# Two attention layers and two feed-forward layers on 8 cores: the setup stage merged into the first attention, its load order changed, and the key and query parts laid by transfers within SBUF

## What was changed

`stage_setup0` is gone. Its loads, splits and tables move into the first attention, each with a semaphore of its own; raw weights and small tables stand in buffers that later take the feed-forward weights. SyncE issues x, `ident`, wq, bq and the mask first, and ScalarE's queue ctxT, wk, bk, wv and the tables. In group 0 the pieces go keys, rows, queries, values, and VectorE makes the lowest parts. Stacks are laid band by band from the parts in SBUF. The 16 select rows of `ks` come from DRAM. The feed-forward weights are loaded in batch 1, and their scales taken at batches 3, 6 and 10 (before 0, 6, 10).

```diff
+def lay_stack(eng, tile, parts, order, laid):
+    row = 0
+    for first, n in order:
+        for a in range(first, first + n):
+            for m in range(C):
+                at = row * DK + m * DK // C
+                eng.dma_start(tile[at:at + DK // C, :, :], parts[:, a, m, :]).then_inc(laid, 16)
+            row += 1
...
+    FIRST_ORDER = (K0, K1, X0, X1, Q0, Q1, V0, V1)
+    kind = lambda j: (j // PIECES, FIRST_ORDER[j] if j < PIECES else j % PIECES)
-        W_SCALES, W_START, W_STEPS = (0, 6, 10), 1, 4 * 4 * len(w_names)
+        W_SCALES, W_START, W_STEPS = (3, 6, 10), 4, 4 * 4 * len(w_names)
...
-                    if i == X1 and g < NG:
-                        sp.wait_ge(lo_ready, 2 * g + 1)
-                        store_parts("k0", kp, g, k_stored)
                     if i == Q1 and g < NG:
-                        load_parts("k0", ks, K_ORDER, g, k_stored, ks_loaded)
-                    if i == K1 + 1 and g > 0:
-                        sp.wait_ge(lo_ready, 2 * g)
-                        store_parts("q0", qp, g - 1, q_stored)
-                    if i == K1 + 2 and g > 0:
-                        load_parts("q0", qs, Q_ORDER, g - 1, q_stored, qs_loaded)
+                        lay_parts(ks, kp, K_ORDER, g, 0, ks_laid)
+                    if i == K1 + 2 and g > 1:
+                        lay_parts(qs, qp, Q_ORDER, g - 1, 1, qs_laid)
...
+                sp.dma_start(x[0][:, :, :], ap["x"][0:G, :, :].rearrange("b q d -> q b d")).then_inc(x_here, 16)
+                sp.dma_start(keep["ident"][:, :], ap["ident"]).then_inc(ident_here, 16)
+                load_weight(sp, "wq")
+                sp.dma_start(keep["bq"][:, :], ap["bq"]).then_inc(b_here["bq"], 16)
+                sp.dma_start(keep["mask"][:, :], ap["mask"]).then_inc(mask_here, 16)
                 load_c(1)
                 load_x(1)
-                sp.dma_start(dram["line"], keep["line"][:, :]).then_inc(line_stored, 16)
+                lay_parts(ks, kp, K_ORDER, 0, 0, ks_laid)
                 sp.wait_ge(mask_neg, 1)
                 sp.dma_start(dram["mask_row"][:, :], pads[:, :]).then_inc(mask_stored, 16)
-                for g in range(2, XSLOTS):
-                    load_x(g)
+                for u in range(2):
+                    sp.dma_start(ks[u][STACK:ROWS, :, :].bitcast(U16), ap["select_bits"]).then_inc(select_here, 16)
+                lay_parts(qs, qp, Q_ORDER, 0, 1, qs_laid)
+                load_x(2)
+                load_c(2)
                 sp.wait_ge(pads_built, 2 * SLOTS)
                 sp.wait_ge(mask_stored, 16)
                 for t in range(SLOTS - 1):
                     load_pads(t)
+                load_weight(sp, "wo")
...
                 for j in range(AHEAD):
                     piece(j)
-                for n in w_names:
-                    sp.dma_start(w4["q"][n][:, :], ap[n]).then_inc(w_loaded, 16)
...
                 for t in range(B + 2):
                     if t + SLOTS - 1 < B:
                         load_pads(t + SLOTS - 1)
+                    if t == 1:
...
+                        for n in w_names:
+                            sp.dma_start(w4["q"][n][:, :], ap[n]).then_inc(w_loaded, 16)
...
```

More of the change, by code:

```diff
@@ L241, in stage_attn0 @@
     NPIECES = OWN_FIRST + OWN_PIECES * OWN
-    BY_ACT = lambda j: W_FIRST <= j < OWN_FIRST or j < W_FIRST and j % PIECES in (X0, X1)
+    BY_ACT = lambda j: W_FIRST <= j < OWN_FIRST or j < W_FIRST and kind(j)[1] in (X0, X1)
     TAIL = S - 2 * KC
@@ L278, in stage_attn0 @@
         x_loaded = [sem(f"x_loaded{u}") for u in range(XSLOTS)]
-        c_loaded, k_stored, q_stored, ks_loaded, qs_loaded = [[sem(f"{n}{u}") for u in range(2)] for n in (
-            "c_loaded", "k_stored", "q_stored", "ks_loaded", "qs_loaded")]
+        c_loaded, ks_laid, qs_laid = [[sem(f"{n}{u}") for u in range(2)] for n in ("c_loaded", "ks_laid", "qs_laid")]
+        LAID = 16 * STACK // DK * C
         pad_loaded, stored = [[sem(f"{n}{u}") for u in range(SLOTS)] for n in ("pad_loaded", "stored")]
@@ L292, in stage_attn0 @@
         blank = sem("blank")
+        x_here, c_here, ident_here, mask_here, tables_here, select_here, gates_here, line_here = [sem(n) for n in (
+            "x_here", "c_here", "ident_here", "mask_here", "tables_here", "select_here", "gates_here", "line_here")]
+        b_here = {b: sem(b + "_here") for b in ("bk", "bq", "bv", "bo")}
+        w_here = {w: sem(w + "_here") for w in ("wk", "wq", "wv", "wo")}
+        w_round, w_split, built, pool_built, gated, scaled_bq, line_mm, line_ready, lo_first = [sem(n) for n in (
+            "w_round", "w_split", "built", "pool_built", "gated", "scaled_bq", "line_mm", "line", "lo_first")]
+        thirds = lambda t, n: t[:, n * C * D:(n + 1) * C * D].rearrange("p (c n) -> p c n", c=C)
+        spare = w4["q"]["w_up"]
+        raw = {w: thirds(w4["q"]["w_down"], n) for n, w in enumerate(("wk", "wq", "wv"))}
+        raw["wo"] = thirds(spare, 0)
+        edge = C * D
+        causal = spare[0:T + 1, edge:edge + 2 * T].rearrange("p (a n) -> p a n", a=2)
+        io = spare[0:T + 1, edge + 2 * T:edge + 3 * T]
+        gate_in = spare[:, edge + 3 * T:edge + 3 * T + 4]
+        rel = spare[0:32, edge + 3 * T + 4:edge + 3 * T + 4 + H]
+        onehot = spare[0:32, edge + 3 * T + 4 + H:edge + 3 * T + 4 + H + LINE]
+        TABLES, BUILT = 3, 4
         mask_eq, mask_neg, mask_stored = sem("mask_eq"), sem("mask_neg"), sem("mask_stored")
@@ L298, in stage_attn0 @@
         line_stored, w_scaled, w_chain = sem("line_stored"), sem("w_scaled"), sem("w_chain")
-        W_SCALES, W_START, W_STEPS = (0, 6, 10), 1, 4 * 4 * len(w_names)
+        W_SCALES, W_START, W_STEPS = (3, 6, 10), 4, 4 * 4 * len(w_names)
         def w_done(t):
-            return sum(3 if n % G > 1 else 1 for n in range(W_START, t))
+            return sum(3 if n % G else 2 for n in range(W_START, t))
         def bank(j):
@@ L313, in wait_emptied @@
                 return
-            g, i = divmod(j, PIECES)
+            g, i = kind(j)
             if j < W_FIRST and i in (X0, X1):
@@ L328, in wait_emptied, with wait_lowest @@
                 eng.wait_ge(rest_ready, 4 * g + {K0: 1, K1: 2, Q0: 3, Q1: 4}[i])
+        def wait_lowest(eng, g, n):
+            if g == 0:
+                eng.wait_ge(lo_first, n + 1)
+            elif g > 0:
+                eng.wait_ge(lo_ready, 2 * (g - 1) + n + 1)
         def between(t, quarter, do):
@@ L344, in own_view, with load_weight @@
             return tile[:, :, :, :].rearrange("p c g n -> p c (g n)")[:, :, 0:S]
+        def load_weight(eng, w):
+            eng.dma_start(raw[w], ap[w].rearrange("(c p) n -> p c n", p=128)).then_inc(w_here[w], 16)
         with nc.Block() as block:
@@ L362, in load_c, with lay_parts @@
                                 .then_inc(c_loaded[g % 2], 16)
[L364 to L369, removed]
+                def lay_parts(tile, parts, order, g, n, laid):
+                    wait_lowest(sp, g, n)
                     wait_from_one(sp, st_mm, 4 * G * (g - 1))
-                    load_stack(sp, tile[g % 2], dram[name], order, g, done[g % 2])
+                    lay_stack(sp, tile[g % 2], parts[g % 2], order, laid[g % 2])
                 def load_own(n):
                     if n < OWN:
-                        sp.wait_ge(piece_mm, PIECES * (NG - 2 + n) + V1 + 1 if n < 2 else OWN_FIRST + OWN_PIECES * (n - 1))
+                        if n < 2:
+                            sp.wait_ge(c_low, NG - 1 + n)
+                        else:
+                            sp.wait_ge(piece_mm, OWN_FIRST + OWN_PIECES * (n - 1))
                         for h in range(C):
@@ L389, in store_own_k @@
                 def store_own_k(n):
-                    sp.wait_ge(lo_ready, 2 * NG + n + 1)
+                    sp.wait_ge(lo_ready, 2 * (NG - 1) + n + 1)
                     for a in range(PARTS):
@@ L406, in piece @@
                         return
+                    if g == 0:
+                        return
                     if i == X1 and g < NG:
@@ L451, in _ @@
                     load_pads(t)
+                load_weight(sp, "wo")
+                sp.dma_start(keep["bo"][:, :], ap["bo"].rearrange("(a n) -> a n", a=1).to_broadcast([T, D]))\
+                    .then_inc(b_here["bo"], 16)
+                sp.dma_start(gate_in[:, 0:2], ap["g_xattn"].rearrange("(a n) -> a n", a=1).to_broadcast([128, 2])).then_inc(gates_here, 16)
+                sp.dma_start(gate_in[:, 2:4], ap["g_ffn"].rearrange("(a n) -> a n", a=1).to_broadcast([128, 2])).then_inc(gates_here, 16)
+                sp.dma_start(rel, ap["rel_bias"]).then_inc(line_here, 16)
+                sp.dma_start(onehot, ap["onehot"]).then_inc(line_here, 16)
+                sp.dma_start(keep["select"][STACK:STACK + 2 * HALF, :], ap["select"]).then_inc(select_here, 16)
+                load_x(3)
                 for j in range(AHEAD):
                     piece(j)
-                for n in w_names:
```

(158 more changed lines are left out.)

15 lines of the change are left out of this document (6 added, 9 removed).

## The program it belongs to

```python
def _L0_xattn_ref(q, k, v, Wq, bq, Wk, bk, Wv, bv, Wo, bo, mask, causal):   # 16 heads of 16
    qh = (q @ Wq.T + bq).reshape(Bq, Tq, H, DK).transpose(0, 2, 1, 3)
    kh = (k @ Wk.T + bk).reshape(Bq, Tk, H, DK).transpose(0, 2, 1, 3)
    vh = (v @ Wv.T + bv).reshape(Bq, Tk, H, DK).transpose(0, 2, 1, 3)
    logits = jnp.einsum('bhqd,bhkd->bhqk', qh, kh) / jnp.sqrt(jnp.float32(DK))
    ...                                     # causal mask and key mask
    alphas = jax.nn.softmax(logits, axis=-1)
    context = jnp.einsum('bhqk,bhkd->bhqd', alphas, vh)
    return context.transpose(0, 2, 1, 3).reshape(Bq, Tq, D) @ Wo.T + bo

x = x + jnp.tanh(g_xattn[0]) * _L0_xattn_ref(_layernorm(x, axis=-1), ctx_1024, ctx_1024, ...)
x = x + jnp.tanh(g_ffn[0]) * _L0_ffn_ref(_layernorm(x, axis=-1), L0_ffn_w_gate, L0_ffn_w_up, L0_ffn_w_down)
x = x + jnp.tanh(g_xattn[1]) * _L1_xattn_ref(_layernorm(x, axis=-1), ctx_1024, ...)
x = x + jnp.tanh(g_ffn[1]) * _L1_ffn_ref(_layernorm(x, axis=-1), L1_ffn_weight)
```

## Baseline

| | |
|---|---|
| median of 3 runs | 712.36 us (711.31 to 712.94) |
| the profiled execution's own time | 715.38 us |
| its span, slowest core (3) | 712.5 us |
| spans of the 8 cores | 699.4 to 712.5 us |
| busy: PE, DVE, ACT, POOL | 70%, 68%, 61%, 33% of the span |
| DMA | 66.88 MB, mean 94 GB/s |

### Its profile

How to read it: one execution, slowest core, us unless ns; L and a number is a source line. 1 busy time by engine, 2 the same in 40 slices (tenths; PEclk the granted TensorE clock), 3 DMA queues, 4 the chain that set the end, 5 groups by cost and what they waited for, 6 DMA issues and landing times. The chain is left out here.

```text
span 712.5 us, 13466 instructions; the slowest of 8 cores (699.4 to 712.5 us)
## 1 busy us (share of the span) xinstructions
PE 499.8 (70%) x4835; PEld 427.2 (60%) x4835; DVE 481.9 (68%) x1088; ACT 433.9 (61%) x751; POOL 231.7 (33%) x253
## 2 busy tenths in 40 slices
PE   0463789898999999889838999976300056439884
PEld 0462678787878888767628999866200056126662
DVE  0543378888878887656455764999999943437872
ACT  1731678777778788856614655986948534237551
POOL 0240256575665667122210003524017602300000
PEclk9976889999999999999977999996755566557997
DMA  5377966766676857514424000000000075896100
GB/s 130 96 151 153 252 122 156 159 142 139 140 147 147 165 118 168 122 34 97 98 55 162 0 1 1 0 1 0 0 0 0 0 165 117 146 173 131 48 8 12
DMA packets 61429, 66.88 MB, mean 94 GB/s; under 512 B 28832, under 2 KB 58677, under 8 KB 59445
## 3 DMA queue, kind: packets, MB, share of 16 engines
q1 hardware_dynamic: 57789, 62.32, 40.6%
q10 hardware_dynamic: 3576, 3.71, 2.1%
HBM read 48.06 MB, written 17.96 MB: 93 GB/s over the span
## 5 line engine op out<-in xcount | busy, mean ns | idle before, releaser
L875 DVE TENSOR_REDUCE b_S<-b_S 100x8 f32<-100x800 f32 x64 | 63.6, 994 | 31.8 <-PE b_S L537 31.8
L713 ACT CAST b_qs<-b_ST 16x400 bf16<-16x400 f32 x128 | 56.0, 483 | 42.4 <-PE b_ST L562 41.4
L722 ACT ACTIVATE b_p<-b_ST 100x400 f32<-100x400 f32 x128 | 57.4, 500 | 8.8 <-PE b_ST L537 7.8
L996 POOL TENSOR_TENSOR b_rstd<-b_ve,neg_half 100x1 f32<-100x1 f32 x32 | 17.8, 557 | 119.7 <-DVE b_ve L906 119.7
L534 PE MATMUL b_S<-b_pad_rhs,ones_ident 101*100 101x400 bf16 x128 | 44.5, 348 | 11.8 <-issue 11.8
L537 PEld LDWEIGHTS b_S<-b_ks,b_qs 96*100 96x100 bf16 x512 | 44.0, 131 | 6.5
L1739 DVE CUSTOM_DVE_ANT_0 h_biased<-h_S,h_bias 100x361 f32<-100x361 f32 x64 | 32.4, 528 | 21.2 <-PE h_S L1462 14.8
L537 PEld LDWEIGHTS b_ST<-b_qs,b_ks 112*100 112x100 bf16 x512 | 42.5, 127 | 6.1
L537 PE MATMUL b_S<-b_ks,b_qs 96*100 96x100 bf16 x512 | 46.1, 214 | 0.0
L76 PE MATMUL c_P<-ident,part 128*128 128x128 f32 x5 | 1.9, 423 | 62.7 <-DVE part L1293 37.3
L71 PE MATMUL c_P<-c_xhigh,c_w_up_high 128*128 128x400 f32 x96 | 36.3, 378 | 13.2 <-ACT up L1131 13.2
(11 more groups left out here) (336 smaller groups left out, 1791.1 us busy)
## 6 DMA issues: line engine op xcount, KB each, us to landing
b_qs<-scratch_q SPq DMA_DIRECT2D x16, 400.0 KB, 7.9
scratch_k<-b_kp SPq DMA_DIRECT2D x8, 600.0 KB, 5.3
b_ks<-scratch_k SPq DMA_DIRECT2D x8, 600.0 KB, 7.0
scratch_q<-b_qp SPq DMA_DIRECT2D x8, 600.0 KB, 4.3
b_ks<-scratch_k SPq DMA_DIRECT2D x8, 400.0 KB, 8.4
b_qs<-scratch_q SPq DMA_DIRECT2D x16, 200.0 KB, 5.2
scratch_xn1T<-xnT SPq DMA_DIRECT2D x28, 100.0 KB
up<-scratch_xn1T SPq DMA_DIRECT2D x7, 400.0 KB, 8.5
```

The lines of the kernel that those rows point to most:

```text
L713: nc.scalar.copy(qs[t // G % 2][STACK:ROWS, HALF * h + 4 * b:HALF * h + 4 * b + 4, t % G * T:(t % G + 1) * T], ST[(4 * t + 2 * h) % len(ST ...
L722: nc.scalar.activation(p[r][:, :, :].rearrange("p j n -> p (j n)"), ST[n % len(ST)][0:T, 0:4 * T], ACT.Exp).then_inc(p_ready, 1)
L875: dve.tensor_reduce(top.rearrange("p (a j) -> p a j", a=2), SC[:, :, 0:4 * T].rearrange("p a (j n) -> p a j n", n=T), AX_X, ALU.max)\
L996: pool.tensor_tensor(rstd[:, :], ve[:, :], keep["neg_half"][0:T, 0:1], ALU.pow).then_inc(pow1, 1)
```

## Forecast, written ahead of the run

Latency, not work, was taken to bound the first 65 us, before any attention batch can start; steady batches, paced by PE, should not move. Gains of 21 + 6 - 3 = 24 us gave 688 us, range 677 to 702.

## Measured

Run time went up by 13.2%.

The changed kernel takes 807.8 us (805.17 to 814.8) against 712.65 us: the ratio is 1.132, with a 95% interval of 1.127 to 1.136. Both medians take in every run, while ratios here go by the fast runs alone (one of the four, at 814.8 us, was slow, with one die of the chip at a lower clock). In the profiled execution the slowest core is now core 0, with a span of 805.8 us.

What follows compares the result with a forecast made beforehand.

Steps and rivals of the forecast that it cites:

- 24 transfers ... about 10 us of issue in a group of 33 us, which should hide: SyncE, each group: 24 transfers in place of 9, at some 0.42 us each, their issue hidden within the group.
- The way named for the other side: Later 7 groups: slow 8-partition transfers within SBUF make PE wait some 5 us and more each; about 725 us; slower 0.08.
- The forecast of the first score: Group 0 on PE: first score at about 44 us instead of 64.90, so 21 us gained.
- Projections were to start at 14.5 us: Group 0: some 11 us of loads, 2 of start, 1.5 to split; projections from about 14.5 instead of 25.3.
- The gain counted for the weights: Weights wanted at batch 3 instead of 0: DVE's 6.4 us wait for q_w_down mostly goes, 6 us gained.
- the cost set against it: Some 3 us lost, as 2.8 MB of weights run just ahead of group 1's query parts.

## Afterwards

### Why the prediction was wrong

The forecast was 688 us, 24 us faster; the kernel takes 807.8 us, 95 us slower.

**The main cause is where the transfers within SBUF write.** Each stack is laid by 12 transfers, and each writes 8 neighbouring partitions. With nothing else of the change, these transfers alone took the kernel before to 798.7 us; with everything else of the change and the stacks through DRAM it took 717.5. Writing the same 8 rows 12 partitions apart, with the same bytes and issues, brought the changed kernel from 807.8 to 710.5 us. With every other partition of 16 it took 747.1, and with 16 neighbours 734.9. From its first issue to its last landing the key stack of batches 12 to 15 took 22.1 us with 8 neighbours, 13.8 with every other partition, 12.9 with 16 neighbours and 10.3 with 12 apart. Traffic while a key stack was laid was 70 to 77 GB/s, 109 to 115, 116 to 126 and 128 to 142 in the same order. So in these four shapes the reach over partitions sets the pace; the number of written rows changes it little, and the DMA engines' share does not tell it.

The Trainium skill, on its page "SBUF — State Buffer" in the section "Door 1: The DMA port swizzle", says that a transfer's bandwidth depends on how many of SBUF's 16 DMA ports its partitions reach, with four neighbouring partitions on one port. By it 8 neighbours reach 2 ports, every other of 16 and 16 neighbours 4, and 8 partitions 12 apart 8. The order of our four rates agrees. The page gives 104 GB/s measured for 4 ports, beside our 109 to 126 of all traffic, and 189 for 8 ports, which our 128 to 142 do not reach. No run here looks at a port itself, so why the reach matters is the page's account and not shown here.

The Trainium skill's page "DMA: Bandwidth & Descriptors", in the section "Why a DMA increments its semaphore by 16 and not by 1", says that a copy uses the largest number of engines up to 16 that divides both sides' slowest dimension. For 8 rows from 128 that is 8, and the trace agrees: a DMA share of 0.50 while little else ran. It is true here and not what cost the time: with 16 rows the share rose to 0.74 to 0.88 and the rate stayed near that of every other partition.

**The step that failed: "24 transfers ... about 10 us of issue in a group of 33 us, which should hide".** It priced a transfer by its issue, at 0.42 us of the old loads, and took its landing for free. An issue takes at least 0.61 us, and a stack then takes longer to land than its issue. For batches 12 to 15 of the changed kernel the key transfers were issued from 177.3 us and landed by 199.4; the query transfers were issued from 194.2 to 206.5 and landed by 218.3, 0.09 us before PE took them up. Those 41 us are more than the 33 us that a group had.

**The way named for the other side was the right one, sized too small.** It said that transfers writing only 8 partitions could run several times slower, with 5 us and more lost at each group, and gave that 725 us. PE waited 9 to 11 us at four of the seven later groups and less at the others, 49.6 us in all until the last landing of a query stack, and after the waits it worked at the lower level of its clock, 1.2 GHz (0.54 us a matmul instead of 0.34). From the first score to the feed-forward stage the changed kernel needs 388.7 us against 307.1, 81.6 more. It also lost 13.3 us ahead of the first score, which that sentence did not count. Together these are the 95 us. The chance of slower, 0.08, was too low for a mechanism whose rate no row had shown.

**The forecast of the first score, at about 44 us instead of 64.9, was too early even without that cause.** With the stacks quick (12 apart) it came at 56.3 us, with the stacks through DRAM at 60.3. Two terms were missing. Projections were to start at 14.5 us and started at 21.7: the loads that group 0 needs had landed by about 12 us, near what the forecast said, but ScalarE, which rounds the context, was itself stuck issuing two small tables. The changed kernel's timeline for ScalarE:

```profile
4.45 6.80 ACTq L739 DMA_DIRECT2D q_w_up<-in_ones_ident  x1
11.28 6.51 ACTq L740 DMA_DIRECT2D bv_sb<-in_bv  x1
17.82 1.28 ACT L743 ACT_TABLE_LOAD   x1 [17.82 <-issue]
19.11 0.86 ACT L743 CAST w_gate_high<-c_first 128x800 fp32r<-128x800 f32 x1
```

13.3 us for two issues, then the table load, then the cast on which all projections wait. And SyncE's order puts 24 issues of group 0, some 16 us even when the writes are quick, ahead of the pads that the first score also needs.

**The gain counted for the weights was there, and the cost set against it was too small.** The forecast gave 6 us for weights that are wanted three batches later, and took off 3 us because their 2.8 MB run just ahead of group 1's query parts. In the kernel with the writes 12 apart, batch 3 is reached 15.3 us earlier than before, of which the first score had brought 8.6 at batch 0, so 6.7 came after it. Batches 4 to 6 give 11 us back: the 2.8 MB of weights stood ahead of group 1's query stack, PE waited 3.7 us and ran at half clock. With the stacks through DRAM it waited 8.5 us there, and the kernel took 717.5 us. Moving the weights behind that stack brought 704.3 us (0.9867 of before), against 710.5 (0.9956). Some 4.5 us are still given back between batches 4 and 6 there; VectorE's scale of the first weights, 2.4 us, which ran ahead of batch 3 before, now lies in that stretch (at 99.6 us), but what takes the 4.5 us was not tried. In that kernel the time from first score to feed-forward stage is 307.1 us, as before, and the gain is about what the earlier first score brings: 7.3 us by the profile, 9.6 by the medians.

**The feed-forward stage and what follows did not move**, as forecast: 340.5 us before, 338.9 after.

### What to carry to other kernels

Price a transfer within SBUF by the partitions that it writes as well as by its bytes and its issue: here the same bytes and issues took 807.8 or 710.5 us. Lay rows of a stack so that one transfer's rows lie far apart, where the arithmetic lets you choose their order (here keys and queries only had to agree). Before replacing a path through DRAM, work out the rate that the new path needs in one group's time, and look for a row that shows that rate for that shape; if none does, give the slow case a real chance. And look at what is issued ahead of the next thing that an engine waits for: weights ahead of a stack took back 6 us, as the run without it showed; small tables on ScalarE's queue and pads behind stacks look the same in the timeline, but were not tried.

### What the runs showed that was not expected

- Issuing can hold the engine that issues, not only the transfers: a query stack of 12 transfers held SyncE 20.86 us, where 7.9 us were enough once the writes were spread. Two tables of 40 and 100 KB cost ScalarE 6.80 and 6.51 us; what held it there was not tried.
- Busy DMA engines are no measure of rate: a share of 0.74 to 0.88 moved 116 to 126 GB/s (16 neighbouring partitions written), and 0.45 to 0.49 moved 128 to 142 (8 partitions 12 apart).
- A wait of 3 to 11 us cost PE more than the wait: the matmuls after it took 0.54 us instead of 0.34 (1.2 instead of 2.4 GHz), and over 100 to 300 us the mean granted clock fell from 1.00 to 0.83 and 0.85.
